# Each term of q and k stored once, and returned to its rows in pieces of 4 and 8 KB

## The chip, the cores and the metric

The kernel runs on all eight cores of one Trainium2 chip. Each core works through 8 of the 64 sequences, alone. The metric is the device time in microseconds of the slowest core; three runs of the kernel before gave 173.03, 174.29 and 174.11, median 174.11.

## The reference

Two decoder layers on x (64 sequences of 128 tokens, 128 features), with a context of 120 tokens for each sequence and one mask (1 x 1 x 128 x 120). Each step adds to x:

```
x = x + L0_attn(layernorm(x))                  # long convolution (FFT), gelu, gate, linear
x = x + L0_xattn(layernorm(x), ctx, ctx, mask) # 16 heads of 8 dimensions, softmax over 120 tokens
x = x + L0_ffn(layernorm(x))                   # low rank, gelu
x = x + L1_attn(layernorm(x))                  # self attention on one projection
x = x + L1_xattn(layernorm(x), ctx, ctx)       # linear attention, layernorm at its end
x = x + L1_ffn(layernorm(x))                   # FP4 blocks of 16, silu gate
```

The change lies in L0_xattn, whose core is

```
Q, K, V = (split_heads(t @ w.T + b) for t, w, b in ((q, w_q, b_q), (k, w_k, b_k), (v, w_v, b_v)))
scores = jnp.einsum('bhqd,bhkd->bhqk', Q, K) / np.sqrt(HD)
scores = jnp.where(mask == 0, -1e9, scores)
out = jnp.einsum('bhqk,bhkd->bhqd', jax.nn.softmax(scores, axis=-1), V)
```

## The kernel before

A core takes its 8 sequences as 4 groups (G) of 2 sequences, 256 columns (W). Each engine has a list of steps in the table ORDER, written `step.indices`, which fixes its instruction order by hand; PE's entries also carry the PSUM bank. Semaphores tie the lists together. SP issues nearly all DMAs, in its list's order, and waits in that order too.

For L0_xattn, the 16 heads stand as 8 pairs. Q and K are split into three bf16 terms, high, mid and low. ACT casts the high term (`query_high`), POOL subtracts (`query_left`), ACT casts the mid term (`query_mid`), POOL makes the low one (`query_low`); `key_high` to `key_low` do so for each half of the keys (4 sequences, 512 columns). A scalar product of 8 dimensions becomes one of 48 rows for a head: 8 dimensions times 6 pairs of terms. For that, `q6` and `k6` hold 96 rows (2 heads of a pair x 8 dimensions x 6 terms) and the pairs one after the other along a row; in `k6` the rows of the other head are zero. As the terms come out of the projection with a dimension of a head in each of 128 rows, they go through DRAM: `store_keys` and `store_queries` write each term once for every row that needs it (`s_k`, `s_q`: [128, 6, 1024] bf16), and `place_keys` and `place_queries` read them back into their rows, in pieces of 512 B.

With both placed, PE forms for each group 8 times a product (`peaks.gbi`, L622 and L626) whose row maxima DVE takes (`nm`, L1001). Their negatives, in two bf16 terms, are turned, stored (`s_n`) and placed as rows 96 to 99 of `q6`; in `k6` these rows hold ones and zeros, written by `place_ones`, a DMA on ACT's queue from a small tile that DVE's `head_ones` makes. `scores.gbi` (L645, L649) then multiplies 100 rows, ACT takes the exponential, `weigh` applies the values.

Ahead of that stands the convolution of L0_attn: `taps_sum`, `spectra`, `inverse`, `gates`, `mixes`, `finals`; and behind it the FFN and layer 1, one group after another, interleaved.

Of the kernel before, what the change touches and what calls it, by code (L numbers as in the profile page):

```python
# [49 lines left out]
def run(engine, stages, banks=None):  # L50


    for step in ORDER[engine].split():
# [9 lines left out]
        keys.0@0 keys.1@1 taps_sum@2 taps_spectrum@3 any_rows@2 spectra.0@0 turn0.0@3 spectra.1@4 turn0.1@5  # L63
        spectra.2@6 turn0.2@0 inverse.0@7 spectra.3@2 gates.0@7 mixes.0@5 inverse.1@6 inverse.2@0 finals.0@6
        gates.1@2 mixes.1@0 gates.2@6 mixes.2@2 turn0.3@0 finals.1@6 inverse.3@2 finals.2@6 turn1.0@0 mixes.3@5
        queries.0@0 gates.3@6 values.0@2 values.1@0 turn1.1@7 turn1.2@3 pen_turn@4 queries.1@7 queries.2@3
        kv_rows.0@7 kv_rows.1@6 kv_rows.2@5 finals.3@4 kv_rows.3@3 peaks.000@4 peaks.001@0 values.2@2
        peaks.002@1 peaks.003@7 peaks.010@0 kv_sums.0@4 peaks.011@1 values.3@7 turn1.3@6 peaks.012@0 peaks.013@1
        peaks.100@6 queries.3@0 kv_sums.1@4 peaks.101@2 peaks.102@1 peaks.103@6 turn_shifts.0@3 peaks.110@5
        peaks.111@4 peaks.112@3 peaks.113@7 peaks.200@6 peaks.201@5 peaks.202@1 peaks.203@4 peaks.210@3  # L70
        peaks.211@0 peaks.212@7 peaks.213@6 scores.000@5 scores.001@2 scores.002@1 scores.003@5 scores.010@4
        scores.011@2 scores.012@3 scores.013@0 turn_shifts.1@4 weigh.00@5 peaks.300@3 peaks.301@6 peaks.302@5
        weigh.01@0 peaks.303@6 peaks.310@3 peaks.311@5 peaks.312@0 turn_raw.00@4 turn_raw.01@2 scores.100@6
        turn_shifts.2@7 peaks.313@1 scores.101@4 turn_on.00@6 turn_on.01@2 scores.102@7 scores.103@3
        scores.110@6 scores.111@2 project.0@7 scores.112@3 weigh.10@1 scores.113@3 scores.200@2 scores.201@1
        scores.202@3 scores.203@7 turn_shifts.3@2 weigh.11@6 scores.210@2 scores.211@7 turn2.0@6 scores.212@3
        scores.213@2 turn_raw.10@7 rank.0@6 weigh.20@3 ffn_hidden.0@6271 turn_raw.11@0 weigh.21@5 turn_on.10@2
        scores.300@0 lows.0@3 turn_on.11@2 scores.301@1 scores.302@5 project.1@2 ffn_out.0@3 turn_raw.20@7
        turn_raw.21@2 scores.303@6 scores.310@0 scores.311@1 scores.312@5 scores.313@7 weigh.30@2 turn_on.20@5
        turn_on.21@1 turn2.1@0 weigh.31@7 turn3.0@5 project.2@1 turn_raw.30@2 features.0@5 turn_raw.31@7  # L80
        energies.0@1 turn_on.30@2 turn_on.31@7 feature_rows.0@5 rank.1@0 project.3@7 turn_e.0@1
        ffn_hidden.1@2634 turn2.2@7 rank.2@7 self_out.0@1 turn2.3@6 ffn_hidden.2@7520 lows.1@3 rank.3@6
        ffn_out.1@7 ffn_hidden.3@6354 lows.2@2 lows.3@6 turn_weight.0@4 ffn_out.2@2 turn_weight.1@5 turn4.0@3
        turn_weight.2@6 ffn_out.3@7 lin_queries.0@2 turn3.1@7 turn_weight.3@3 features.1@7 numerators.0@4
# [9 lines left out]
        phases.0 state_weights phases.1 phases.2 stats0.0 phases.3 moments0.0 phases.4 phases.5 exponents
        phases.6 phases.7 stats0.1 stats0.2 masks.0 masks.1 masks.2 moments0.1 moments0.2 oscillations stats0.3
        masks.3 shift0.0 shift0.1 masks.4 head_ones shift0.2 moments0.3 split_biases.0 split_biases.1 products.0
        shift0.3 y_cos.0 products.1 any_copy y_cos.1 products.2 y_cos.2 products.3 gating.0 split_biases.2
        add0.0 split_biases.3 stats1.0 moments1.0 gating.1 y_cos.3 gating.2 add0.1 shift1.0 stats1.1 moments1.1
        add0.2 stats1.2 moments1.2 shift1.1 split_biases.4 query_bias.0 shift1.2 table_step.00 table_step.01
        table_step.02 query_bias.1 query_bias.2 gating.3 pen_copy add0.3 stats1.3 moments1.3 peak.000 peak.001  # L100
        shift1.3 key_features.0 peak.002 peak.003 peak.010 peak.011 key_features.1 peak.012 peak.013
        key_features.2 peak.100 shifts.0 shift_rests.0 peak.101 query_bias.3 peak.102 peak.103 peak.110 peak.111
        peak.112 peak.113 peak.200 peak.201 peak.202 table_step.03 peak.203 shifts.1 peak.210 peak.211
        shift_rests.1 peak.212 peak.213 table_step.04 shifts.2 table_step.05 shift_rests.2 peak.300 peak.301
        table_step.06 peak.302 table_step.07 peak.303 invert_sums.00 invert_sums.01 normalize.00 peak.310
        normalize.01 table_step.08 table_step.10 peak.311 peak.312 peak.313 add1.0 stats2.0 table_step.11
        table_step.12 table_step.13 table_step.14 shifts.3 table_step.15 shift_rests.3 moments2.0 table_step.16
        table_step.17 table_step.18 table_step.20 table_step.21 table_step.22 apply2.0 table_step.23
        key_features.3 invert_sums.10 normalize.10 table_step.24 table_step.25 table_step.26 table_step.27
        invert_sums.11 normalize.11 add1.1 stats2.1 add2.0 moments2.1 stats3.0 invert_sums.20 invert_sums.21  # L110
        normalize.20 normalize.21 moments3.0 apply2.1 shift3.0 add1.2 stats2.2 invert_sums.30 invert_sums.31
        normalize.30 normalize.31 moments2.2 energy_max.0 table_step.28 apply2.2 add1.3 invert.0 stats2.3
        moments2.3 apply2.3 self_add.0 stats4.0 add2.1 moments4.0 stats3.1 moments3.1 shift4.0 shift3.1 add2.2
        stats3.2 add2.3 stats3.3 moments3.2 moments3.3 shift3.2 query_features.0 denominators.0 shift3.3
        reciprocals.00 reciprocals.01 energy_max.1 ratios.00 ratios.01 stats4b.0 invert.1 moments4b.0 self_add.1
        shift4b.0 energy_max.2 stats4.1 moments4.1 energy_max.3 lin_add.0 shift4.1 stats5.0 moments5.0 invert.2
        self_add.2 shift5.0 stats4.2 invert.3 moments4.2 self_add.3 stats4.3 shift4.2 x_peaks.0 query_features.1
        moments4.3 denominators.1 x_scales.0 reciprocals.10 reciprocals.11 ratios.10 shift4.3 ratios.11
        query_features.2 x_inverses.0 denominators.2 stats4b.1 reciprocals.20 moments4b.1 reciprocals.21
        ratios.20 ratios.21 shift4b.1 x_adding.0 query_features.3 stats4b.2 denominators.3 moments4b.2  # L120
        reciprocals.30 reciprocals.31 shift4b.2 ratios.30 lin_add.1 ratios.31 stats5.1 moments5.1 stats4b.3
        lin_add.2 moments4b.3 shift5.1 stats5.2 moments5.2 shift4b.3 x_peaks.1 x_scales.1 shift5.2 x_inverses.1
        x_peaks.2 x_scales.2 lin_add.3 x_inverses.2 stats5.3 moments5.3 x_adding.1 gating5.00 shift5.3
        h_peaks.00 x_adding.2 h_scales.00 h_inverses.00 x_peaks.3 gating5.01 x_scales.3 h_peaks.01 x_inverses.3
        h_scales.01 h_inverses.01 h_adding.00 gating5.10 x_adding.3 h_peaks.10 h_scales.10 h_adding.01
        gating5.11 gating5.20 h_peaks.11 h_inverses.10 h_peaks.20 h_scales.11 gating5.21 h_scales.20
        h_inverses.11 h_inverses.20 h_peaks.21 gating5.30 h_scales.21 h_inverses.21 h_adding.10 gating5.31
        h_adding.11 h_peaks.30 h_adding.20 h_peaks.31 h_taking.20 h_scales.30 down_add.0 h_inverses.30
# [1545 lines left out]
```

## Time and profile before

| | |
|---|---|
| median of three runs | 174.11 us |
| the profiled execution | 174.95 us |
| its slowest core (core 4), first to last instruction | 173.2 us |
| cores, shortest to longest | 166.3 to 173.2 us |
| busy: PE, DVE, ACT, POOL | 138.1, 124.3, 121.4, 80.1 us |
| DMA | 14584 packets, 10.83 MB, 13670 packets under 2 KB |

Times of rows are microseconds from the start of the span on core 4. Busy time of an engine is only worth something where the chain of waits runs through it; what a DMA costs is seen where an engine idles until it lands. A line number names a line of the kernel before.

### The profile page before, as it was taken

What the parts mean: (1) busy time and instruction counts of PE and PEld (TensorE: products, weight loads), DVE (VectorE), ACT (ScalarE), POOL (GpSimd) and SP (SyncE); (2) the same over time, 40 slices, a digit from 0 to 9 for tenths busy, and PEclk for the clock granted to TensorE, in tenths of its full rate; (3) what the DMA queues carried; (4) which work ended last, traced back from release to release, by engine and by line L of the source; (5) the groups of instructions that cost most, each with busy time, mean ns of one, the idle gap of its engine ahead of it and who ended that gap; (6) DMA issues with size and microseconds to landing.
All of it is one profiled execution on the core that took longest, in us unless ns stands there. A gap on an engine that the chain in (4) does not pass through costs nothing.

```text
span 173.2 us, 3356 instructions; the slowest of 8 cores (166.3 to 173.2 us)
## 1 busy us (share of the span) xinstructions
PE 138.1 (80%) x1078; PEld 98.0 (57%) x1078; DVE 124.3 (72%) x406; ACT 121.4 (70%) x309; POOL 80.1 (46%) x125
## 2 busy tenths in 40 slices
PE   0098998894929999999999979698886467984973
PEld 0037887662717666777687643586764243553763
DVE  0763999742935997986562863686899978899780
ACT  8737576886433274488999799988976397868551
POOL 8234796999200300013011163404365768899900
PEclk9999999999996999999999999999999969999699
DMA  3898328068589150000000000000000000000011
GB/s 119 150 277 325 87 74 170 13 199 237 147 187 146 35 149 16 4 9 6 6 0 4 2 0 4 0 0 0 6 0 0 0 0 0 0 2 2 30 34 62
DMA packets 14584, 10.83 MB, mean 63 GB/s; under 512 B 1605, under 2 KB 13670, under 8 KB 14566
## 3 DMA queue, kind: packets, MB, share of 16 engines
q1 hardware_dynamic: 14434, 10.48, 23.7%
q10 hardware_dynamic: 132, 0.13, 0.6%
q8 instruction: 9, 0.15, 0.4%
q14 instruction: 9, 0.07, 0.2%
HBM read 6.74 MB, written 3.74 MB: 60 GB/s over the span
## 4 chain that ended last, share of the span: by engine, by line
PE 46%; DVE 17%; ACT 17%; DMA 8%; issue 7%; POOL 2%; SPq 1%; DVEq 0%; POOLq 0%
PE bank L664 5%; PE bank L645 4%; PE bank L649 4%; PE bank L522 4%; DMA all_keys<-in_all_keys 3%; DVE nm L1001 3%; DMA q<-s_q 3%; ACT xn L280 3%; DVE wide L975 3%; PE bank L622 3%; PE bank L846 3%; PE bank L626 2%; PE bank L594 2%; PE bank L505 2%; PE bank L826 2%
## 5 line engine op out<-in xcount | busy, mean ns | idle before, releaser
L270 POOL TENSOR_TENSOR n_rs<-n_mv,neg_half 128x2 f32<-128x2 f32 x28 | 20.0, 719 | 57.6 <-DVE n_mv L265 56.3
L1001 DVE TENSOR_REDUCE nm<-bank 128x4 f32<-128x480 f32 x32 | 19.3, 650 | 8.6 <-PE bank L626 8.6
L280 ACT ACTIVATE xn<-x,n_nb,n_rs 128x128 f32<-128x128 f32 x40 | 17.5, 492 | 7.3 <-DVE n_nb L274 7.3
L1302 ACT ACTIVATE probs<-bank 120x512 f32<-120x512 f32 x32 | 16.7, 614 | 6.5 <-PE bank L649 6.2
L622 PE MATMUL bank<-pen,identb 128*128 128x480 bf16 x32 | 12.3, 383 | 5.9 <-issue 3.2
L826 PE MATMUL bank<-guT,xT 128*128 128x352 f32 x32 | 12.3, 527 | 4.8 <-ACT dnT L1370 3.3
L957 DVE TENSOR_TENSOR x<-bank,x 128x256 f32<-128x256 f32 x12 | 5.0, 420 | 12.6 <-PE bank L690 7.0
L257 DVE BATCH_NORM_STATS2 n_st<-x 128x6 f32<-128x128 f32 x48 | 11.4, 279 | 2.8 <-DMA x<-in_x 2.5
L649 PE MATMUL bank<-q,k 100*128 100x128 bf16 x128 | 12.4, 218 | 0.0
L626 PE MATMUL bank<-k,q 96*128 96x240 bf16 x64 | 12.3, 274 | 0.0
L645 PE MATMUL bank<-penT,identb 128*128 128x512 bf16 x32 | 12.2, 381 | 0.1
L649 PEld LDWEIGHTS bank<-q,k 100*128 100x128 bf16 x128 | 9.9, 97 | 3.9
L826 PEld LDWEIGHTS bank<-guT,xT 128*128 128x128 f32 x32 | 6.6, 220 | 9.0 <-issue 4.7
L1221 ACT COPY xT<-bank 128x256 f32<-128x256 f32 x24 | 8.6, 368 | 3.8 <-PE bank L505 3.6
L1455 POOL TENSOR_TENSOR x<-x,all_rows 128x256 f32<-128x256 f32 x12 | 9.2, 784 | 4.1 <-ACT xn L280 2.1
L522 PE MATMUL bank<-xT,all_late 128*128 128x256 f32 x24 | 7.5, 402 | 2.9 <-ACT xT L1221 2.8
L846 PE MATMUL bank<-dnT,hT 128*128 128x128 f32 (+1 forms) x48 | 7.3, 299 | 2.5 <-ACT hT L1386 2.5
L505 PE MATMUL bank<-all_first,xn 128*128 128x128 f32 x40 | 8.1, 286 | 1.4 <-ACT xn L280 1.2
L594 PE MATMUL bank<-all_keys 128*128 128x512 f32 x2 | 2.1, 1142 | 8.8 <-DMA all_keys<-in_all_keys 8.8
L626 PEld LDWEIGHTS bank<-k,q 96*128 96x128 bf16 x64 | 6.5, 101 | 4.0 <-issue 0.6
L664 PE MATMUL bank<-probs,vbd 120*32 120x128 f32 x256 | 8.6, 276 | 0.0
L846 PEld LDWEIGHTS bank<-dnT,hT 128*128 128x128 f32 (+1 forms) x48 | 6.5, 209 | 3.2 <-issue 2.3
(235 smaller groups left out, 410.5 us busy)
## 6 DMA issues: line engine op xcount, KB each, us to landing
k<-s_k SPq DMA_DIRECT2D x8, 192.0 KB, 6.5
q<-s_q SPq DMA_DIRECT2D x4, 384.0 KB, 6.1
all_late<-in_all_late SPq DMA_DIRECT2D x1, 883.0 KB, 10.1
s_k<-k SPq DMA_DIRECT2D x2, 384.0 KB, 5.0
s_q<-q SPq DMA_DIRECT2D x4, 192.0 KB, 3.2
x<-in_x SPq DMA_DIRECT2D x4, 128.0 KB, 4.5
s_k<-k SPq DMA_DIRECT2D x2, 256.0 KB, 4.9
s_q<-q SPq DMA_DIRECT2D x4, 128.0 KB, 2.9
```

What stands on the lines that cost most here:

```text
L270: pool.tensor_tensor(self.rs[:, g, :], self.mv[:, g, :, 1], self.half[:], ALU.pow).then_inc(self.rstd_ready, 1)
L280: last = act.activation(out[:, b, :], x[:, b, :], ACT.Identity, bias=self.nb[:, g, b:b + 1], scale=self.rs[:, g, b:b + 1])
L522: columns.mark(pe.matmul(out[:, 0:W], weight, value, start=True, stop=True), what, g)
L622: pe.matmul(out[:, 0:4 * LC].rearrange("p (h k) -> p h k", h=4), identb[:], pen[:].unsqueeze(1).broadcast_to([P, 4, LC]), start=True, stop ...
L626: last = pe.matmul(out[:, 2 * t * LC:2 * (t + 1) * LC].rearrange("p (h k) -> p h k", h=2), q6[0:PR, g, pair, b * L:(b + 1) * L], k6[0:PR, ...
L645: pe.matmul(out[:].rearrange("p (h q) -> p h q", h=4), identb[:], penT[:].unsqueeze(1).broadcast_to([P, 4, P]), start=True, stop=False)
L649: last = pe.matmul(out[:, at:at + P], k6[0:NR, g, h // 2, h % 2, b * P:(b + 1) * P], q6[0:NR, g, h // 2, b * L:(b + 1) * L], start=False, ...
L664: last = pe.matmul(out[32 * t:32 * t + 32, half_ * P:(half_ + 1) * P], vbd[:, j, 32 * h:32 * h + 32], probs[:, j % 2, h, :], start=(two_ = ...
L826: pe.matmul(out[:, 0:IN], xT[:, g, b * P:(b + 1) * P], guT[:, i, :], start=True, stop=True).then_inc(gu_made, 1)
L846: last = pe.matmul(out[:, b * P:(b + 1) * P], hT[0:n, j % 2, f, :], dnT[0:n, f, :], start=(f == 0), stop=(f == 2))
L1001: dve.tensor_reduce(nm[:, g, b, :, 2 * i:2 * i + 2].rearrange("p j s -> p s j"), banks.of["peak", u][:, 0:4 * LC].rearrange("p (s j k) -> ...
L1302: act.activation(probs[:, j % 2, 4 * i:4 * i + 4, :].rearrange("p h q -> p (h q)"), banks.of["score", u][0:LC, :], ACT.Exp, scale=float(HD ...
```

## The change

What is done with the terms: the columns of the query and key weights are sorted on the host so that the projection gives the 128 rows in the order dimension (16: both heads of a pair) times pair (8). A term is stored once ([16 dimensions, 8 pairs x columns] in DRAM) and a row of `q6` or `k6` is then one piece: 8 pairs x 256 columns = 4 KB of q, 8 pairs x 512 columns = 8 KB of k. `k6` changes its layout to [row, half, head of the pair, pair, 512 columns]. A key placement of one half becomes 12 transfers (6 pairs of terms x 2 heads) of 8 rows; a query placement of one group becomes 3: the high term to 48 rows (three copies of 16, read by a broadcast of size 3), the mid term to 32 (two copies), the low term to 16. The shifts of a group go back in one transfer of 4 rows x 4 KB, the three rows of parts in one. The rows of ones come by a load from an input (`heads`), on SP's queue, 4 rows x 2 halves x 16 KB.

```
-                at, m = (0, 3, 5)[n], 3 - n
-                sp.dma_start(k_dram[:, at:at + m, i * H2:(i + 1) * H2],
-                             k3[:, i, n].unsqueeze(1).broadcast_to([P, m, H2])).then_inc(k_stored, 16)
+                sp.dma_start(k_dram[i, n].rearrange("d (s w) -> (d s) w", w=H2), k3[:, i, n]).then_inc(k_stored[n], 16)
+
+            def place_keys(i, t):
+                n = KEY_TERMS[t]
+                sp.wait_ge(k_stored[n], 16 * (i + 1))
+                if i > 0:
+                    sp.wait_ge(k_placed, 2 * 16 * TERMS * i)
+                if t == 0:
+                    sp.wait_ge((k_zeroed, k_copied)[i], 4)
+                for j in range(2):
+                    at = (2 * t + j) * HD
+                    sp.dma_start(k6[at:at + HD, i, j].rearrange("d s w -> d (s w)"),
+                                 k_dram[i, n, j * HD:(j + 1) * HD]).then_inc(k_placed, 16)
...
-                src = bass.AP(q_dram.tensor, q_dram.offset + g * W,
-                              [[B * L, PR], [PR * B * L, PAIRS], [1, W]])
-                sp.dma_start(q6[0:PR, g], src).then_inc(q_placed[g % 2], 16)
+                sp.dma_start(q6[2 * HD * at:2 * HD * (at + m), g].rearrange("p s w -> p (s w)"),
+                             q_dram[g, n].unsqueeze(0).broadcast_to([m, 2 * HD, PAIRS * W])).then_inc(q_placed[g % 2], 16)
...
-            def place_ones():
-                act.wait_ge(ones_ready, 1)
-                act.dma_start(k6[PR:NR].rearrange("p g s j w -> p (g s) (j w)"),
+            def load_ones():
+                sp.dma_start(k6[PR:NR].rearrange("p i j s w -> p i (j s w)").bitcast(F32),
+                             A["heads"].unsqueeze(1).broadcast_to([4, 2, PAIRS * H2])).then_inc(ones_placed, 16)
...
-        keys.0@0 keys.1@1 taps_sum@2 taps_spectrum@3 any_rows@2 spectra.0@0 turn0.0@3 spectra.1@4 turn0.1@5
+        taps_sum@0 turn0.0@1 taps_spectrum@0 spectra.0@2 keys.0@0 spectra.1@3 any_rows@2 spectra.2@1 inverse.0@0
...
-        query_high.2 key_mid.1 query_mid.1 query_mid.2 value_copy.0 value_copy.1 key_values.0 apply1.3
+        query_high.1 query_high.2 xT1.3 query_mid.1 key_values.0 key_values.1 query_mid.2 value_copy.0
```

All five tables of ORDER are written anew. Line numbers after the change are some 9 to 15 higher.

PE, the beginning of its list (all_keys holds the key weights and half of the context; L594 and, after, L603 are the key products; L552 and L561 the spectra). Before:

```order
L594 MATMUL bank<-all_keys 128x512 [waits keys_loaded]
L594 MATMUL bank<-ctx_last,all_keys 128x512 [waits keys_loaded,ctx_loaded]
L529 MATMUL bank<-wk,probs 128x128 [waits states_ready,weights_made]
L536 MATMUL bank<-taps,all_first 128x128 [waits taps_ready,first_loaded]
L536 MATMUL bank<-taps,all_first 128x128
L581 MATMUL bank<-all_first,any_w 128x128 [waits masks_ready,taps_ready]
L552 MATMUL bank<-xn,all_first 128x256 [waits n0_normed,first_loaded,k_high]
L552 MATMUL bank<-xn,all_first 128x256
```

After:

```order
L538 MATMUL bank<-wk,probs 128x128 [waits states_ready,weights_made]
L514 MATMUL bank<-all_first,xn 128x128 [waits n0_normed,first_loaded]
L514 MATMUL bank<-all_first,xn 128x128
L545 MATMUL bank<-taps,all_first 128x128 [waits taps_ready,first_loaded]
L545 MATMUL bank<-taps,all_first 128x128
L561 MATMUL bank<-xn,all_first 128x256 [waits n0_normed,first_loaded]
L561 MATMUL bank<-xn,all_first 128x256
L603 MATMUL bank<-all_keys 128x512 [waits keys_loaded,spec_ready]
L561 MATMUL bank<-xn,all_first 128x256 [waits n0_normed]
```

Both key products stood first; the first now stands behind the first spectrum, the second 30 rows further down.

SP, from the first key placement to the first placement of q (k is `k6`, q the tiles `q3` and `q6`). Before:

```order
L1549 DMA k<-s_k 48x8x256 [waits k_stored,k_copied,k_zeroed]
L1549 DMA k<-s_k 48x8x256 x3
L1586 DMA b_parts<-b_part 1x16x24 [waits pool_steps,dve_steps]
L1586 DMA b_parts<-b_part 1x16x24 x2
L1557 DMA s_q<-q 128x256 [waits q_high]
L1557 DMA s_q<-q 128x2x256 [waits act_steps]
L1557 DMA s_q<-q 128x3x256 [waits pool_steps]
L1536 DMA s_k<-k 128x3x512 [waits k_stored,k_high]
L1557 DMA s_q<-q 128x256 [waits q_high]
L1565 DMA q<-s_q 96x8x256 [waits q_stored_even]
```

After, from the same placement on (the store of half 0's low term and three more pairs of its transfers stand between this and the next piece):

```order
L1539 DMA s_k<-k 128x512 [waits k_high]
L1526 DMA all_late<-in_all_late 128x1766
L1539 DMA s_k<-k 128x512 [waits act_steps]
L1550 DMA k<-s_k 8x4096 [waits k_zeroed,k_high_stored]
L1550 DMA k<-s_k 8x4096
L1550 DMA k<-s_k 8x4096 [waits k_high_stored]
```

and where q of group 0 comes in:

```order
L1582 DMA b_parts<-b_part 3x1x384 [waits pool_steps,dve_steps]
L1557 DMA s_q<-q 128x256 [waits q_high]
L1550 DMA k<-s_k 8x4096 [waits k_low_stored]
L1550 DMA k<-s_k 8x4096
L1557 DMA s_q<-q 128x256 [waits act_steps]
L1557 DMA s_q<-q 128x256 [waits pool_steps]
L1539 DMA s_k<-k 128x512 [waits k_high_stored,k_high]
L1564 DMA q<-s_q 48x1x2048 [waits q_high_stored]
L1564 DMA q<-s_q 32x1x2048 [waits q_mid_stored]
L1564 DMA q<-s_q 16x2048 [waits q_low_stored]
L1539 DMA s_k<-k 128x512 [waits k_mid_stored,act_steps]
```

Four key transfers became twelve, the last two behind the first store of q; one placement of q became three, each waiting for its own term, and a store of the second half of k went ahead of them. The load of all_late now waits behind the first key store.

SP, the second half of k and q of group 1. Before:

```order
L1536 DMA s_k<-k 128x512 [waits k_low]
L1565 DMA q<-s_q 96x8x256 [waits q_stored_odd]
L1565 DMA q<-s_q 96x8x256 [waits q_placed_even,q_stored_even]
L1549 DMA k<-s_k 48x8x256 [waits k_stored]
L1549 DMA k<-s_k 48x8x256 x3
```

After, from the last of eight key transfers on:

```order
L1550 DMA k<-s_k 8x4096 [waits k_placed,k_mid_stored]
L1550 DMA k<-s_k 8x4096
L1557 DMA s_q<-q 128x256 [waits q_high_stored,q_high]
L1557 DMA s_q<-q 128x256 [waits q_mid_stored,act_steps]
L1539 DMA s_k<-k 128x512 [waits k_low_stored,k_low]
L1557 DMA s_q<-q 128x256 [waits q_low_stored,pool_steps]
L1557 DMA s_q<-q 128x256 [waits q_high_stored,q_high]
L1564 DMA q<-s_q 48x1x2048 [waits q_high_stored]
L1564 DMA q<-s_q 32x1x2048 [waits q_mid_stored]
L1564 DMA q<-s_q 16x2048 [waits q_low_stored]
```

The second half of k was issued behind the queries of groups 1 and 2; now its first eight transfers go ahead of group 1's stores, and wait for all of the first half to have landed (k_placed).

## Rows read from the trace of the kernel before

**Rows 1.** The chain of waits, 0 to 70 us: start us, us, what.
```profile
3.29 5.50 DMA all_keys<-in_all_keys
...
8.83 3.78 PE bank L594 x4
...
31.58 0.49 DVE one L995
...
34.80 2.34 DMA s_q<-q
...
37.16 5.48 DMA q<-s_q
...
42.89 0.36 PE bank L622
...
48.06 3.25 issue
...
54.80 0.66 DVE nm L1001
...
60.95 0.37 PE bank L645
```

**Rows 2.** Timeline of PE, 40 to 61 us: start, us, engine, line, operation, [idle before <-releaser].
```profile
42.89 0.36 PE L622 MATMUL bank<-pen,identb 128*128 128x480 bf16 x1 [2.57 <-DMA q<-s_q]
...
51.30 0.53 PE L622 MATMUL bank<-pen,identb 128*128 128x480 bf16 x1 [3.25 <-issue]
...
57.42 0.37 PE L622 MATMUL bank<-pen,identb 128*128 128x480 bf16 x1
```

**Rows 3.** Tile nm, the row maxima on DVE: duration ns min/median/max.
```profile
L1001 DVE TENSOR_REDUCE nm<-bank x32: 643/650/660, 43.5 to 73.7; 128x4 f32<-128x480 f32 x32
```

**Rows 4.** Stretches: PE, PEld, DVE, ACT, POOL busy, clock, DMA share, GB/s.
```profile
54.80:60.95 6.15, 6.09 (x44) 3.95 (x43) 6.15 (x12) 1.75 (x7) 1.34 (x2) 1.00 0.27 63
...
61.00:98.00 37.00, 36.90 (x520) 26.96 (x521) 26.59 (x88) 28.84 (x68) 4.14 (x5) 1.00 0.08 20
```

**Rows 5.** DMA packets: window 62:66, queue 10 of the page, window 81.5:84.
```profile
DMA packets 784, 0.39 MB, mean 98 GB/s; under 512 B 16, under 2 KB 784, under 8 KB 784
...
q10 hardware_dynamic: 132, 0.13, 0.6%
...
DMA packets 72, 0.02 MB, mean 7 GB/s; under 512 B 72, under 2 KB 72, under 8 KB 72
```

**Rows 6.** DMA rates, windows 13:16, 19.3:21.1, 62:66 and 24.6:31.4, in this order.
```profile
DMA packets 334, 1.07 MB, mean 358 GB/s; under 512 B 30, under 2 KB 141, under 8 KB 334
...
q1 hardware_dynamic: 334, 1.07, 98.9%
...
DMA packets 41, 0.04 MB, mean 23 GB/s; under 512 B 0, under 2 KB 41, under 8 KB 41
...
GB/s 0 0 0 0 0 0 0 0 0 0 10 15 56 67 128 102 118 77 82 251 328 343 333 364 353 343 323 241 133 118 82 51 15 0 0 0 0 0 0 0
...
GB/s 0 0 0 0 0 0 36 42 51 214 178 211 313 316 265 238 169 151 96 112 51 9 36 136 187 238 259 223 223 238 211 136 54 21 57 93 45 18 0 0
```

**Rows 7.** Timeline of POOL, 31 to 38 us: the low term of q, group 0.
```profile
33.77 0.67 POOL L1476 TENSOR_TENSOR q<-two,q 128x256 bf16<-128x256 f32 x1
```

**Rows 8.** Timeline of SP's DMA issues, 24 to 65 us.
```profile
24.64 1.88 SPq L1549 DMA_DIRECT2D k<-s_k  x4
...
31.29 2.36 SPq L1586 DMA_DIRECT2D b_parts<-b_part  x3
...
57.92 1.46 SPq L1579 DMA_DIRECT2D q<-s_n  x2
```

**Rows 9.** Waits of SP: us in total, times, longest.
```profile
SPq L1536 <- POOL k L1468: 2.9, 1, 2.9
```

**Rows 10.** DMA issues of window 56.7:57.9: KB each, us from issue to landing.
```profile
s_q<-q SPq DMA_DIRECT2D x1, 64.0 KB, 1.7
```

More of the change, by code:

```diff
@@ L68 @@
[L68 to L72, printed above, removed]
@@ L93 @@
-    "vector": """
[L94 to L114, printed above, removed]
-        reciprocals.00 reciprocals.01 energy_max.1 ratios.00 ratios.01 stats4b.0 invert.1 moments4b.0 self_add.1
[L116 to L128, printed above, removed]
-        h_scales.31 h_inverses.31 h_adding.21 h_taking.21 down_add.1 h_adding.30 h_taking.30 h_adding.31
-        h_unscaling.30 h_taking.31 h_unscaling.31 down_add.2 down_add.3""",
@@ new lines @@
+        taps_sum@0 turn0.0@1 taps_spectrum@0 spectra.0@2 keys.0@0 spectra.1@3 any_rows@2 spectra.2@1 inverse.0@0
+        spectra.3@2 gates.0@0 mixes.0@3 inverse.1@1 turn0.1@0 turn0.2@3 turn0.3@2 finals.0@1 gates.1@3 mixes.1@0
+        inverse.2@1 inverse.3@0 mixes.2@1 turn1.0@4 gates.2@5 queries.0@2 mixes.3@3 gates.3@1 keys.1@2
+        pen_turn@3 finals.1@5 finals.2@1 finals.3@4 kv_rows.0@5 kv_rows.1@2 kv_rows.2@4 turn1.1@3 values.0@1
+        turn1.2@0 queries.1@6 queries.2@3 peaks.000@0 turn1.3@6 peaks.001@7 peaks.002@3 peaks.003@6 peaks.010@0
@@ L178 @@
+        place_shifts.0 load_gu_high place_queries.30 place_queries.31 place_queries.32 store_shifts.1
+        place_shifts.1 store_shifts.2 place_shifts.2 store_shifts.3 place_shifts.3 store.0 store.1 store.2
+        store.3""",
 }
@@ L648, in scores @@
                     at = (h % 4) * P
[L649 removed]
+                    keys_at = (g % KB) * W + b * P
+                    last = pe.matmul(out[:, at:at + P], k6[0:NR, g // KB, h % 2, h // 2, keys_at:keys_at + P],
                                      q6[0:NR, g, h // 2, b * L:(b + 1) * L], start=False, stop=(h % 4 == 3))
@@ L1272, in query_high @@
                 if g >= 2:
-                    act.wait_ge(q_stored[g % 2], 48 * (g // 2))
+                    for stored in q_stored:
+                        act.wait_ge(stored, 16 * (g - 1))
                 act.copy(q3[:, g % 2, 0], one[:, g]).then_inc(q_high, 1)
@@ L1584, in place_parts @@
                 sp.wait_ge(*pool_own.done("parts_zeros"))
-                for i in range(3):
-                    sp.dma_start(parts[i:i + 1, :], part[:, i, :]).then_inc(parts_placed, 16)
+                sp.dma_start(parts[0:3, :], part[:]).then_inc(parts_placed, 16)
             def store(g):
```

277 lines of the change are left out of this document (152 added, 125 removed).

## The prediction

> **What bounds the kernel now.** I read the chain of waits first [rows 1]. Up to 43 us it is one thread: the load of the key weights, the key products on PE, the convolution, then q of group 0 through its split into three bf16 terms, its store and its placement; the first maximum product, peaks.000, starts at 42.89 when that placement lands. The PE timeline [rows 2] shows the two stalls on placements: 2.57 us before peaks.000 and 3.25 us before peaks.100 (51.30). peaks.200 at 57.42 does not wait. From there DVE's row maxima bound the chain: 32 of them at 650 ns [rows 3], and scores.000 starts at 60.95 [rows 1]. After that PE is busy 36.90 of 37 us until 98 [rows 4]. So whatever is late at scores.000 stays late, and the case is decided by when four placements land: q of groups 0, 1 and 2 and the second half of k.
>
> **Where the placements run.** The closing packets show how many DMA engines a transfer used. The 96-row placement left 784 packets: 96 x 8 = 768 pieces of 512 B and 16 others. The load of ones to 4 rows left 132: 128 pieces of 1 KB and 4. Two 4-row placements of shifts left 72: 64 pieces of 256 B and 8 [rows 5]. So 96 rows ran on 16 engines, 4 rows on 4. The new key placement has 8 rows of 8 KB, and I take 8 engines with one piece each. The query copies have 48, 32 and 16 rows, read with an outermost size of 3, 2 and none; no row shows that form. It could be 16 engines (96 pieces of 4 KB, 6 an engine) or 3, 2 and 16 (engine 0 then gets 16 + 16 + 1 = 33 pieces). I take 3, 2 and 16, because the 4-row transfers followed their outermost size; 16 is the other bound.
>
> **What a piece costs.** Low end: with all engines 98.9% busy they moved 358 GB/s [rows 6], 22.4 GB/s each, so 0.18 us for 4 KB and 0.37 us for 8 KB. High end: while the load of ones ran alone, four engines together wrote rows 96 to 99 at 23 GB/s [rows 6], a quarter of four engines' rate. If four neighbouring rows are held to that, the 8-row key transfer (two sets of four, one piece on each engine) takes 32 KB / 23 GB/s = 1.42 us. The ones row is the nearest: same tile of keys, one engine a row, four rows side by side. But its source was four rows too, so the price could be a price of reading. I take 1.42 us for keys and 0.18 us for a query piece (one engine writes one row, nothing beside it at a third of that rate). Against small pieces the trace says little: the 96-row placement with 512 B pieces held up to 364 GB/s [rows 6], no less than the long pieces.
>
> The Trainium skill, "SBUF — State Buffer", Door 1, says that DMA bandwidth follows the number of ports reached, that four neighbouring partitions share one and that +32 is the same port. The trace agrees with 23 GB/s on four rows beside the page's 27.6. By its 27.2 GB/s and its +32 the rival of shared rows 32 apart, below, would come to 191.
>
> **The change part by part** (clock of the profiled execution, 174.95 us, 0.84 above the median of the three runs).
>
> 1. *Early order.* k's load goes behind the x loads, and both key products leave the place ahead of taps_sum; the first returns between spectra.0 and spectra.1, the second behind gates.3. They took 3.78 us there and their load landed at 8.79 [rows 1]; one of two (1.9 us) is paid inside the spectra, where DVE's products are the chain. I take 1.6 us of gain at query_bias.0, between 0.4 (if spectra wait for it in full) and 2.3. q0's low term, 34.44 before [rows 7], is ready at 32.85.
> 2. *Keys, half 0.* Before: 4 transfers, issued from 24.64 in 1.88 us [rows 8], first bytes a microsecond later by the slices of [rows 6]. Now 12, the first waiting for the high term alone, no longer for POOL's low one (2.9 us of wait [rows 9]), but the 883 KB of all_late go ahead: 22.5. At 1.42 us each the engines 0 to 7 are taken from 23.5 to 40.5. By the low end 12 x 0.37 = 4.4 us; SP's issues (0.47 us each) set 5.6.
> 3. *q of group 0.* Stores of 64 KB land in 1.7 us when alone [rows 10]; here half of their pieces queue behind the keys on engines 0 to 7 and land about 41. The three copies follow: 33 pieces x 0.18 = 6.0 us on engine 0, to 47.5, plus half a microsecond: peaks.000 at 48, 5 later than before.
> 4. *Keys, half 1, first eight, and q of group 1.* SP issues these eight before q1's stores, and they wait for half 0 to have landed: 42.5 to 53.9 on engines 3 to 7 (engines 0 to 2 are in q0's copies and catch up alone on their rows). q1's terms, ready near 41, are stored behind them, landing at 55; 1 us to the first piece, 6.0 of copies, 0.5: peaks.100 at 62.5, 11 later.
> 5. *Last four key transfers and q of group 2.* 5.7 us and 6.0 us on engine 0 behind q1: 73.7 if nothing overlaps, 69.5 if engines 3 to 7 take their keys beside the query copies. Middle 71.5: peaks.200 14 later. Eight maxima as before: scores.000 at 75.
> 6. *Behind that.* PE has no idle time to absorb it [rows 4]. I give back 1 us: DVE has by then finished all earlier maxima.
> 7. *The rest at nothing.* The load of ones moves from ACT's queue to SP's: 128 KB on four engines, 5.7 us at 23 GB/s, in the stretch before the key stores; it can hold the first of them by a microsecond or two (in the upper end). DVE loses two small operations. One placement of parts for three frees SP 1.5 of its 2.36 us, and one placement of shifts for two 0.7 of 1.46 [rows 8]; no product waits for either. The loads of two table halves move behind shifts; DVE's table steps move to when the maxima are through, inside the time that the late scores leave free. If placements were fast that would cost up to 1 us.
>
> Sum: 174.95 + 14 - 1 = 188, against the median **187**. Its own range is 178 (key pieces at half the price) to 192 (no overlap in step 5).
>
> **Rivals.**
>
> *All 16 engines take each transfer (the other side).* Then a key transfer is 64 KB at 358 GB/s, 0.2 us, and a group of q 1.1 us. q0's low term (32.85) is in DRAM by 34.7 and its copy lands at most 4 us later: peaks.000 at 38.7, peaks.100 at 45.4 without a stall, and DVE's 24 maxima at 650 ns put scores.000 at 56.2, 4.7 before today's. 174.95 - 4.7 - 0.84 = 169.4. It holds as long as q0's last copy lands within 8 us of that 34.7; beyond, peaks.000 is later than 42.89. For it: half as many bytes are stored and everything is issued earlier. Against it: the packet counts of [rows 5]. Chance 0.15.
>
> *Few engines, each at its own rate.* Keys are done near 30, q0's copies start at 34.5 and take 6.0: peaks.000 at 41.1, 1.8 early; but q1's low term comes 2 us later than before (the value and key-value products go ahead of it), eight key transfers stand ahead of its stores, and its copies take 6 more: peaks.100 at 51.2, peaks.200 at 58, peaks.300 at 66.2 with fewer scores before it. Lag 2 to 3: 177. For it: the one slow transfer to few rows [rows 6] also read from few; no row shows a load from DRAM slowed by its rows. Chance 0.18.
>
> *Keys slow, query copies on 16 engines.* q0 1.1 us behind the keys: peaks.000 at 43.5; q1 stored at 55, placed at 57.6; the last four keys 5.7 us: scores.000 near 67.5, 6.6 late: 181. Chance 0.12. The Trainium skill, "DMA: Bandwidth & Descriptors", Rules for kernel authors, says that a leading zero-stride broadcast of c copies holds the DMA to at most c engines; by that this case is out and the sum stays 187. No run so far shows it.
>
> *Nothing measurable.* The copies are slow but the early gain pays for it, within 1% (1.74 us, about what these runs can tell from no change): 174. Against it, peaks.100 and peaks.200 have no slack of 4 us to give. Chance 0.09.
>
> *The forecast, and rows 32 apart share as neighbours do.* Then engines 0 and 2 of the first query copy (rows 0 to 15 and 32 to 47) move 131 KB at 23 GB/s, 5.7 us in place of 2.9, and that twice on the path (groups 0 and 1): 193. Chance 0.08.
>
> *The forecast itself:* 0.38.
>
> **How the numbers follow.** The likeliest is 187. Faster by over 1%: the first rival and a little of the even one, 0.16. Same: 0.09. Slower: 0.38 + 0.18 + 0.12 + 0.08 less a remainder, 0.75. The range from 172 to 193 leaves out the first rival (0.15) and little above.
>
> **What the changed profile would show.** Packet counts: a key transfer of 8 pieces with 8 closing packets (forecast), or 16 engines with smaller pieces. The landing of k's 64 KB transfers: about 1.4 us apart (forecast), 0.4 to 0.5 apart (own rate). The 48-row copy of q: 5 us and more, against 2.5 on 16 engines. PE idle before peaks.000, peaks.100, peaks.200 named after q or k from DRAM, together 15 us and more; SP waiting for stored terms. query_bias.0 near 30. DMA's mean busy share between 24 and 60 below a half with the engines' rate low. If PE enters peaks.100 before 48, the forecast is wrong, and it fell at the engines (closing packets) or at the price of a piece (spacing of landings).

## The result and the profile after

The changed kernel takes **191.56 us** (median of six runs, 189.21 to 192.73) against 173.78 for the kernel before beside it: 1.0988 times as long, 95% interval 1.0904 to 1.1072. The forecast was 187 and its range 172 to 193.

The page of the profile after (times of its rows are on core 7, its slowest): busy time of each engine, then, in 40 slices of 4.73 us, PE's busy share and granted clock and the DMA rate, and the packets.

```profile
span 189.3 us, 3398 instructions; the slowest of 8 cores (186.3 to 189.3 us)
...
PE 141.7 (75%) x1078; PEld 100.4 (53%) x1078; DVE 127.4 (67%) x404; ACT 122.0 (64%) x309; POOL 79.4 (42%) x125
...
PE   0079999907945893799999998969787839676764
...
PEclk9999999975795799699999999999998766999999
DMA  5961853432441143000000000000000000000011
GB/s 118 201 183 31 179 191 80 112 94 83 83 112 63 57 125 78 8 3 7 5 10 0 3 2 0 3 0 0 0 2 3 0 0 0 0 0 3 0 59 55
DMA packets 6330, 9.26 MB, mean 49 GB/s; under 512 B 1324, under 2 KB 4816, under 8 KB 6112
```

8254 packets and 1.6 MB fewer are moved, and the engines' busy times are within a few us of before. The loss is idle time between 32 and 80 us, and TensorE at its lower clock there: the slices granted 0.5 to 0.7 lie among or behind slices in which PE was idle or 30 to 70% busy. By stretches, with columns as in [rows 4] (the two behind the engines are PE's granted clock and the DMA share):

```profile
24.00:32.00 8.00, 7.82 (x45) 5.65 (x44) 6.20 (x18) 5.79 (x15) 4.60 (x6) 1.00 0.42 130
32.00:44.00 12.00, 5.85 (x34) 3.93 (x33) 3.98 (x20) 5.06 (x13) 6.53 (x10) 0.83 0.40 100
44.00:59.00 15.00, 10.18 (x50) 6.90 (x50) 6.62 (x13) 7.74 (x25) 5.09 (x16) 0.73 0.37 91
59.00:69.50 10.50, 9.94 (x54) 6.22 (x55) 7.95 (x15) 1.00 (x4) 0.67 (x1) 0.77 0.26 77
69.50:80.00 10.50, 6.14 (x62) 4.18 (x65) 5.19 (x14) 3.87 (x8) 0.00 (x0) 0.88 0.21 60
```

Where it idles stands in PE's timeline, the lines that answer to [rows 2]: the first maximum product of groups 0, 1, 2 and 3.

```profile
43.99 0.56 PE L631 MATMUL bank<-pen,identb 128*128 128x480 bf16 x1 [5.72 <-DMA q<-s_q]
...
59.08 0.56 PE L631 MATMUL bank<-pen,identb 128*128 128x480 bf16 x1 [4.87 <-issue]
...
66.00 0.36 PE L631 MATMUL bank<-pen,identb 128*128 128x480 bf16 x1 [0.48 <-DVE nm L1006]
...
76.89 0.36 PE L631 MATMUL bank<-pen,identb 128*128 128x480 bf16 x1 [4.36 <-issue]
```

Before, two waits stood here, 2.57 and 3.25 us, and group 3 had none; now they are 5.72, 4.87 and 4.36. The chain of waits says on what: q of group 0 is ready earlier (`one` at 29.16, before 31.58), but from the last issue of its copies to their landing 8.67 us pass against 5.48 for the one placement of before.

```profile
29.16 0.50 DVE one L1000
...
31.51 2.86 DMA s_q<-q
...
35.08 8.67 DMA q<-s_q
...
54.21 4.87 issue
```

SP's timeline shows the second half of it (start, us from the first to the end of the last of the group):

```profile
33.11 2.44 SPq L1564 DMA_DIRECT2D q<-s_q  x3
35.65 0.36 SPq L1539 DMA_DIRECT2D s_k<-k  x1
36.12 8.74 SPq L1550 DMA_DIRECT2D k<-s_k  x8
44.96 1.50 SPq L1557 DMA_DIRECT2D s_q<-q  x2
...
48.43 1.90 SPq L1564 DMA_DIRECT2D q<-s_q  x3
```

The eight key transfers that took 8.74 us to issue were held up by one wait: six had gone by 38.82, and the last two stood until 44.14 for the key store of 35.65 (SP's waits: three on s_k, the longest 5.2 us). That store landed after 8.5 us; in e1 below, where the copies run on 16 engines, the same store takes 2.0. Group 1's first store, whose high term was there at 38.53, stood on SP behind the waiting key transfers until 44.96.

The other two terms of group 1 came late by another way. ACT's list has the copy of `turn1.3` ahead of `query_mid.1`, and PE's list has `turn1.3` behind peaks.000, so ACT too waited for q of group 0:

```profile
45.41 0.37 ACT L1226 COPY xT<-bank 128x256 f32<-128x256 f32 x1 [6.18 <-PE bank L514]
45.68 0.41 ACT L1284 CAST q<-two 128x256 bf16<-128x256 f32 x1
```

The mid term was there at 46.09 and the low one at 46.84 (in e1, with the same lists, 39.70 and 40.45), so without SP's wait the copies of group 1 would still have gone only after 46.84. While q of group 0 is copied, 35 to 43.8 us, the DMA queue looks like this (share of 16 engines; KB and us to landing of the issues):

```profile
DMA  0000097426997123729525532754233010111101
GB/s 0 0 19 19 37 149 149 93 74 224 368 284 130 74 74 112 224 51 200 102 19 75 93 74 37 186 112 112 75 112 112 37 75 37 61 42 65 61 28 79
...
q1 hardware_dynamic: 339, 0.85, 40.3%
...
s_k<-k SPq DMA_DIRECT2D x1, 128.0 KB, 8.5
```

At its end one or two of the 16 engines are busy. In the packet records the 4 KB pieces run two at a time from 40.3 us on, and the last one alone until 43.3: a transfer read as [3][16] and one as [2][16] run out on two engines and then one.

### The profile page after: what moved, and what is told of

It is laid out like the page before. It is cut to its first block, busy times and chain, and to the rows that moved or that the text cites. A ratio compares the mean times of both kernels' runs of the same rounds, so it can differ in the third digit from the quotient of the medians.

```text
span 189.3 us, 3398 instructions; the slowest of 8 cores (186.3 to 189.3 us)
## 1 busy us (share of the span) xinstructions
PE 141.7 (75%) x1078; PEld 100.4 (53%) x1078; DVE 127.4 (67%) x404; ACT 122.0 (64%) x309; POOL 79.4 (42%) x125
## 2 busy tenths in 40 slices
DMA packets 6330, 9.26 MB, mean 49 GB/s; under 512 B 1324, under 2 KB 4816, under 8 KB 6112
## 4 chain that ended last, share of the span: by engine, by line
PE 44%; ACT 14%; DVE 13%; POOL 10%; issue 9%; DMA 8%; SPq 1%; DVEq 0%; POOLq 0%; ACTq 0%
PE bank L631 5%; PE bank L675 5%; DMA q<-s_q 5%; PE bank L635 4%; PE bank L655 4%; PE bank L531 4%; PE bank L660 4%; POOL k L327 3%; PE bank L514 3%; ACT xn L290 2%; DMA x<-in_x 2%; POOL k L353 2%; PE bank L724 2%; POOL k L345 2%; DMA s_q<-q 2%
## 5 line engine op out<-in xcount | busy, mean ns | idle before, releaser
L1006 DVE TENSOR_REDUCE nm<-bank 128x4 f32<-128x480 f32 x32 | 20.0, 654 | 22.1 <-PE bank L635 21.1
L631 PE MATMUL bank<-pen,identb 128*128 128x480 bf16 x32 | 14.4, 451 | 15.4 <-issue 9.2
L635 PE MATMUL bank<-k,q 96*128 96x240 bf16 x64 | 14.5, 316 | 0.0
L631 PEld LDWEIGHTS bank<-pen,identb 128*128 128x128 bf16 x32 | 3.6, 113 | 17.3 <-issue 16.0
L635 PEld LDWEIGHTS bank<-k,q 96*128 96x128 bf16 x64 | 7.4, 116 | 5.9 <-issue 3.2
L1476 POOL TENSOR_TENSOR q<-two,q 128x256 bf16<-128x256 f32 x4 | 2.7, 668 | 17.6 <-ACT q L1284 17.6
L675 PE MATMUL bank<-probs,vbd 120*32 120x128 f32 x256 | 9.5, 294 | 0.0
L341 DVE SCALAR_TENSOR_TENSOR k<-k,q 128x352 f32<-128x352 f32 (+1 forms) x12 | 8.1, 676 | 1.3 <-ACT q L337 1.1
```

The costliest lines, as they stand in the source:

```text
L631: pe.matmul(out[:, 0:4 * LC].rearrange("p (h k) -> p h k", h=4), identb[:], pen[:].unsqueeze(1).broadcast_to([P, 4, LC]), start=True, stop ...
L635: last = pe.matmul(out[:, 2 * t * LC:2 * (t + 1) * LC].rearrange("p (h k) -> p h k", h=2), q6[0:PR, g, pair, b * L:(b + 1) * L], k6[0:PR, ...
L675: last = pe.matmul(out[32 * t:32 * t + 32, half_ * P:(half_ + 1) * P], vbd[:, j, 32 * h:32 * h + 32], probs[:, j % 2, h, :], start=(two_ = ...
L1006: dve.tensor_reduce(nm[:, g, b, :, 2 * i:2 * i + 2].rearrange("p j s -> p s j"), banks.of["peak", u][:, 0:4 * LC].rearrange("p (s j k) -> ...
```

## The experiments

Theory F: the copies of 48 and 32 rows run on 3 and 2 engines because their outermost size is 3 and 2, and what queues behind them on those engines is late. Theory K: rows that stand side by side are written slowly, which makes the 8-row key transfers dear. Theory O: the new order lists are what costs. The kernel before ran beside all of them (medians 174.41 to 174.88), and each ratio is to it.

**Every copy a transfer of its own** (`e1_q_on_16`).

```
-                sp.dma_start(q6[2 * HD * at:2 * HD * (at + m), g]..., q_dram[g, n].unsqueeze(0).broadcast_to([m, 2 * HD, PAIRS * W]))
+                for c in range(at, at + m):
+                    sp.dma_start(q6[2 * HD * c:2 * HD * (c + 1), g]..., q_dram[g, n])
```

> The changed kernel, but each query copy is a transfer of its own (16 rows of 4 KB; six a group in place of three). Theory F (few engines: the copies of 48 and 32 rows run on 3 and 2 engines, one piece behind the other, and stores queue behind them there): 16 engines carry one piece each, a group's copies land within 3 to 4 us, peaks.000 starts at 38 to 40, the stalls ahead of peaks.100 and peaks.300 shrink below 2 us; 172 to 178 us. Theory O (the new order of the steps is what costs): 187 to 193. Theory K (four neighbouring rows are written at 23 GB/s, 1.4 us for a key transfer): the keys stay slow, 181 to 187.

176.41 us, 1.0145 (1.0072 to 1.0218) of the kernel before: 15 of the 18 us are gone with the lists untouched, and SP issues three transfers more a group. PE's timeline: the wait ahead of peaks.000 is gone, and peaks.300 has none. The one ahead of peaks.100 is left, so the expected fall below 2 us came true for group 3 alone.

```profile
38.00 0.37 PE L631 MATMUL bank<-pen,identb 128*128 128x480 bf16 x1
...
50.29 0.56 PE L631 MATMUL bank<-pen,identb 128*128 128x480 bf16 x1 [4.82 <-issue]
...
57.49 0.36 PE L631 MATMUL bank<-pen,identb 128*128 128x480 bf16 x1 [1.52 <-DMA q<-s_q]
```

**The keys' second half behind q** (`e2_keys_behind`). On SP the six steps `place_keys.1` (two transfers each) move behind `place_queries.22`.

```
 store_keys.11
-place_keys.10 place_keys.13 place_keys.15 place_keys.11
 store_queries.10 store_queries.11
 ...
 store_queries.22
-place_keys.14 place_keys.12
 place_queries.21 place_queries.22
+place_keys.10 place_keys.13 place_keys.15 place_keys.11 place_keys.14 place_keys.12
```

> The changed kernel with the twelve transfers of the keys' second half moved on SP behind the queries of group 2, as they stood before. Theory O (on SP the key transfers and their wait for the stored mid term hold up the stores of group 1): peaks.100 by 52 and 174 to 180 us. Theory F: SP is free sooner, but the copies still take 6 us and more of engine 0 and peaks.200 now waits for the keys: 184 to 190.

192.27 us, 1.093 (1.083 to 1.1029). peaks.100 is 4.6 us earlier than in the changed kernel, and peaks.200 waits 7.28 us for the keys instead:

```profile
54.52 0.56 PE L621 MATMUL bank<-pen,identb 128*128 128x480 bf16 x1 [2.80 <-issue]
...
67.47 0.56 PE L621 MATMUL bank<-pen,identb 128*128 128x480 bf16 x1 [7.28 <-DMA k<-s_k]
```

With the keys out of SP's way the high term of group 1 is stored at 39.20, but its mid term is there only at 44.32, since ACT's copy of `turn1.3` still waits for peaks.000. SP's order alone moves the wait and does not remove it; O fails in this form, and so does F's forecast of a small gain.

**The changed movement in the old lists** (`e3_old_order`). All five tables of the kernel before, each placement replaced by its parts, the load of ones behind `load_early`.

```
 store_keys.00 ...
-place_keys.0
+place_keys.00 place_keys.03 place_keys.05 place_keys.01 place_keys.04 place_keys.02
 ...
-place_queries.0
+place_queries.00 place_queries.01 place_queries.02
```

> The changed data movement (single stores, 8-row and 48/32/16-row placements, ones by a load) in the order lists of the kernel before. Theory F: the placements carry the loss with them, 184 to 192. Theory O: 173 to 177.

188.23 us, 1.0804 (1.0731 to 1.0876), as F expected: most of the loss goes with the movement. How much of it is the copies and how much the keys, e6 tells.

**The old movement in the new lists** (`e4_new_order`). The kernel before with the tables of the change; `place_keys.0` stands ahead of `place_parts`, `place_queries` where its third part stood.

```
 store_keys.12 store_queries.12 store_queries.20
-place_queries.10 place_queries.11 place_queries.12
+place_queries.1
```

> The data movement of the kernel before (terms stored three, two and one times, placements of 48 and 96 rows in pieces of 512 B) in the changed order lists. Theory F: the early order's gain stays, 170 to 175. Theory O: 185 to 192.

182.29 us, 1.0441 (1.0346 to 1.0535), between the two. It does not isolate the lists: with each term stored up to three times, SP waits for the key stores until 30.9 and the parts behind them come late. In the new lists, and not in the old, the product that needs the parts stands ahead of the query products of groups 1 and 2, so the high term of group 1 is begun at 43.35 (35.77 in the kernel before) and peaks.100 waits:

```profile
PE bank L664 <- DMA b_parts<-b_part: 3.2, 1, 3.2
PE bank L516 <- issue: 2.9, 1, 2.9
```

So the new lists suit the quick stores of the change and not the old ones. The early gain was missing as well (`one` at 31.65); why is open.

**What is left: stores behind keys** (`e5_q_on_16_keys_split`). e1, and on SP four of the second half's key transfers ahead of group 1's stores, four behind its copies, four behind group 2's stores.

```
 store_keys.11 place_keys.10 place_keys.13
-place_keys.15 place_keys.11
 store_queries.10 ...
 place_queries.10 place_queries.11 place_queries.12
+place_keys.15 place_keys.11
 store_queries.21 place_queries.20 store_queries.22 place_keys.14 place_keys.12
```

> The query copies on 16 engines, and of the keys' second half only four transfers ahead of group 1's stores, four behind its copies, four behind the stores of group 2 (SP's list alone is changed). If what is left of the loss is group 1's stores queueing behind eight key pieces on engines 0 to 7 (the high store took 5.15 us to land there), they land in 2 to 3, peaks.100 starts at 46 to 48 in place of 50.3 and scores.000 at 57 to 58.5: 172.5 to 175 us. If the rest lies in the later order of the steps (scores.000 already stands at 60.8 with the keys ahead, against 60.9 in the kernel before, and the end is 2 us later): 175 to 177 us.

180.17 us, 1.0267 (1.0195 to 1.0339), worse than e1. peaks.100 came to 46.85 as forecast, but the same pieces then stood ahead of group 2's copies: 5.84 us of idle PE ahead of peaks.200 (56.86) in place of 1.52. Neither expectation of the time holds.

**Old lists with copies on 16 engines** (`e6_old_order_q_on_16`). e3 with e1's edit.

> The new data movement with query copies on 16 engines in the order lists of the kernel before (SP: all twelve key transfers of a half at the place of the four). If the copies on few engines were the whole loss, 173 to 176 us. If the 8-row key transfers cost by themselves, twelve SP issues and 8 engines in place of four issues and 16, peaks.200 waits for them as in the old order without the spread copies: 177 to 183 us.

182.51 us, 1.0459 (1.0413 to 1.0504), at the upper end of the second expectation: beside e3, spreading the copies takes off 6 us in the old lists, and the 8-row key transfers cost by themselves. Here the keys' second half stands alone behind q, and shows its price: SP has issued all twelve by 54.28, and PE waits for them until 61.91.

```profile
PE bank L521 <- DMA k<-s_k: 8.7, 1, 8.7
```

The DMA rate from 52 to 60 us:

```profile
GB/s 41 0 82 123 123 0 0 123 164 41 0 123 164 41 0 82 205 54 28 82 287 123 0 41 123 164 0 0 123 164 41 0 82 205 41 0 82 205 41 0
DMA packets 258, 0.64 MB, mean 80 GB/s; under 512 B 121, under 2 KB 185, under 8 KB 185
```

80 GB/s with little but keys in the queue. In the packet records the 96 pieces of 8 KB take 9.7 us from the first to the last, median 842 ns each, 0.8 us a transfer, between the two bounds of the forecast (0.37 and 1.42). In the changed kernel the pieces had taken 309 ns at best and 369 to 477 in the median. Other traffic is not the difference: in e1 the first 64 pieces of the second half, with stores about, have a median of 829 ns.

**Rows 6 apart** (`e7_rows_6_apart`, `e8_old_order_rows_6_apart`, `e9_keys_split_rows_6_apart`: e1, e6 and e5 with this edit).

```
-                    at = (2 * t + j) * HD
-                    sp.dma_start(k6[at:at + HD, i, j]...
+                    at = j * HD * TERMS + t
+                    sp.dma_start(k6[at:at + HD * TERMS - TERMS + 1:TERMS, i, j]...
-                    sp.dma_start(q6[2 * HD * c:2 * HD * (c + 1), g]...
+                    sp.dma_start(q6[c:c + 2 * HD * TERMS - TERMS + 1:TERMS, g]...
```

> As the query copies on 16 engines, but a transfer's rows stand 6 apart in the tiles of q and k (row = 6 x dimension + pair of terms) in place of side by side; the same bytes, pieces, engines and order. Twelve key transfers alone took 9.5 us with pieces of 0.83 us in the run in the old order, where one engine's own rate gives 0.31. If rows side by side are what slows them (theory K with a smaller price), pieces fall to 0.31 to 0.45 us, group 1's high store lands in 2 to 3 us in place of 5.15, peaks.100 starts at 46 to 48.5, scores.000 at 57 to 59: 172 to 175 us. If it is the 8 engines or the reading from DRAM, pieces stay near 0.8 us: 176 to 177.

> The same rows 6 apart in the old order lists with query copies on 16 engines, where PE waits 8.7 us for the twelve key transfers ahead of peaks.200. Rows side by side: the twelve land in 5 to 6 us behind their first issue, peaks.200 at 57 to 58, 176 to 179 us. Engines or reading: 182 to 183.

> Rows 6 apart, with the key transfers of the second half split in three places of SP's list. Rows side by side: q of group 2 no longer queues behind slow key pieces (5.84 us of PE idle ahead of peaks.200), which starts at 52 to 54, scores.000 at 57 to 59: 172 to 175 us. Engines or reading: 179 to 181.

179.39 (1.0248, 1.021 to 1.0286), 181.87 (1.0392, 1.0339 to 1.0445) and 183.65 us (1.048, 1.043 to 1.053): by time all three look like "engines or reading". The pieces say the opposite. In the packet records of e8 the second half's 96 pieces have a median of 454 ns against 842 in e6, and nine in ten are under 552 against 858. What the pieces gave, SP took: an issue with rows 6 apart costs 0.67 us of its time against 0.36. The twelve issues of the second half on SP's timeline in e6:

```profile
49.93 4.35 SPq L1440 DMA_DIRECT2D k<-s_k  x12
```

and in e8:

```profile
52.47 8.06 SPq L1440 DMA_DIRECT2D k<-s_k  x12
```

So rows 6 apart make the pieces faster (the 96 take 7.9 us in e8, at the pace of SP's issues, and 9.7 in e6), which speaks for the part of K that says neighbouring rows are slow, at 0.8 us a transfer and not 1.42; its remedy is no gain here. Rows side by side are not slow wherever they stand, though: in e2 the same twelve transfers, issued in 5.83 us and begun while the last of q's copies still hold some engines, take 7.4 us, median 467 ns. An explanation that fits all three is that eight engines which write eight neighbouring rows in step hold each other up, and no longer once some of them lag; no run shows it by itself. That the slower issues ate the gain is what SP's rows suggest; no run has fast pieces and fast issues.

**The copies stored** (`e10_copies_stored`), the cleanest pair.

```
-                sp.dma_start(q_dram[g, n]..., q3[:, g % 2, n])
+                sp.dma_start(q_dram[g, at:at + m].rearrange("c d (s w) -> (d s) c w", w=W),
+                             q3[:, g % 2, n].unsqueeze(1).broadcast_to([P, m, W]))
...
-                             q_dram[g, n].unsqueeze(0).broadcast_to([m, 2 * HD, PAIRS * W])
+                             q_dram[g, at:at + m].rearrange("c d f -> (c d) f")
```

> The changed kernel with one thing altered: the high and mid term of q are stored three and two times, copies behind one another, so that the same three placements of 48, 32 and 16 rows in pieces of 4 KB read an array whose outermost size is 48, 32 and 16 in place of 3, 2 and 16. Number of transfers, size of pieces, rows, and every list are those of the changed kernel; 192 KB more are stored for each group. Theory F (few engines through the outermost size of 3 and 2): 16 engines take them, the landing falls from 8.7 us to 3 or 4, 173 to 177 us. Theory P (too few or too large pieces): 187 to 192.

177.17 us, 1.0111 (1.0048 to 1.0173). Same number of transfers, same pieces, same rows, same lists, 192 KB more to store a group: 14 us faster. The issues of all four groups (KB, median us to landing), and the packets of the page:

```profile
q<-s_q SPq DMA_DIRECT2D x4, 192.0 KB, 3.4
...
q<-s_q SPq DMA_DIRECT2D x4, 128.0 KB, 2.9
...
q<-s_q SPq DMA_DIRECT2D x4, 64.0 KB, 3.2
...
DMA packets 7974, 10.05 MB, mean 57 GB/s; under 512 B 1432, under 2 KB 6460, under 8 KB 7756
```

The closing packets [rows 5] give the engines by count. A group's copies on 3, 2 and 16 engines close with 21 packets, three transfers on 16 with 48, 27 more; for four groups that is 108, and the packets under 512 B are 1432 here and 1324 in the changed kernel. In e1, six transfers on 16 would be 96, 300 more for four groups; its page has 1624. F is shown; P falls. What is left is the wait ahead of peaks.100, 4.58 us: SP's list puts eight key transfers ahead of group 1's stores (their pieces have a median of 869 ns here), and one of these stores takes 4.95 us to land behind them on the chain. At the last score product this kernel is 0.8 us behind the kernel before (91.62 and 90.80), at the end 2.1.

**Large pieces, all on 16 engines** (`e11_rows_by_head_old_order` in the old lists, `e12_rows_by_head_new_order` in the new). Rows sorted by head, term, dimension; a half of k returns by 2 transfers of 48 rows x 8 KB, a group of q by one of 96 rows x 4 KB; a term is stored by two stores of 64 rows, three, two or one times.

```
-                sp.dma_start(k6[at:at + HD, i, j]..., k_dram[i, n, j * HD:(j + 1) * HD])
+                sp.dma_start(k6[j * PR // 2:(j + 1) * PR // 2, i, j]..., k_dram[i, j].rearrange("t d f -> (t d) f"))
...
+                sp.dma_start(q6[0:PR, g]..., q_dram[g].rearrange("j t d f -> (j t d) f"))
```

> Order lists of the kernel before (ones by a load), large pieces with every transfer on 16 engines: rows sorted by head of the pair, term, dimension, so that a half of k returns in two transfers of 48 rows x 8 KB and a group of q in one of 96 rows x 4 KB; each term is stored three, two or one times, by two stores of 64 rows. SP has 6 stores more a half of k and 3 more a group of q, and 2 key placements fewer. If large pieces gain once all engines carry them, the stalls of 2.6 and 3.3 us ahead of peaks.000 and peaks.100 shrink: 170 to 174 us. If pieces of 512 B were no limit and the extra issues cost on SP (0.45 us each): 174 to 178.

> The same data movement in the changed order lists, where q of group 0 is ready 2.5 us earlier. If that early gain can be kept with placements on 16 engines: peaks.000 at 37 to 39, scores.000 at 55 to 58, 168 to 173 us. If SP's issues and waits eat it: 174 to 178.

180.54 (1.0343, 1.029 to 1.0396) and 185.34 us (1.0609, 1.055 to 1.0667): both expectations of a gain fail, and the times lie above the others too. The placement of 96 rows in 4 KB pieces lands in 4.5 us in the median (e11), in 512 B pieces it had taken 6.1; but SP now spends 3.71 us on the six stores of group 0, the last issue ends at 35.95, and the placement goes at 38.71 where it went at 37.16 before [rows 1]. SP's timeline of e11:

```profile
32.24 3.71 SPq L1451 DMA_DIRECT2D s_q<-q  x6
...
38.71 0.50 SPq L1459 DMA_DIRECT2D q<-s_q  x1
```

What else e11 loses (PE stands 5.65 us ahead of its peaks.100) was not taken apart. In e12 the placement goes at 40.04, and PE waits for q of groups 0 and 2 (its timeline):

```profile
43.83 0.56 PE L621 MATMUL bank<-pen,identb 128*128 128x480 bf16 x1 [5.63 <-DMA q<-s_q]
...
64.15 0.56 PE L621 MATMUL bank<-pen,identb 128*128 128x480 bf16 x1 [4.54 <-DMA q<-s_q]
```

No version beat the kernel before; e10 and e1 come nearest.

## Why the prediction held, and where its terms were off

The mechanism held for the copies of q and not for the keys. That the number was near is in good part luck: scores.000 came 5.6 us earlier than forecast, and behind it 8.6 us more were lost than forecast.

| point | forecast | measured | before |
|---|---|---|---|
| query_bias.0 (`one`) | 1.6 earlier | 29.16, 2.4 earlier | 31.58 |
| half 0 of the keys holds engines 0 to 7 until | 40.5 | 32.9 | |
| peaks.000 | 48 | 43.99 | 42.89 |
| peaks.100 | 62.5 | 59.08 | 51.30 |
| peaks.200 | 71.5 | 66.00 | 57.42 |
| scores.000 | 75 | 69.43 | 60.95 |
| behind it, by the spans | 1 us given back | 7.6 us more lost | |
| median, against 173.78 beside it | 187 | 191.56 | |

*Where the placements run* was right for q: 3, 2 and 16 engines, by e10. The Trainium skill, "DMA: Bandwidth & Descriptors", Rules for kernel authors, has the rule (a leading zero-stride broadcast of c copies confines the DMA to at most c engines); the pair of the changed kernel and e10 agrees, 108 closing packets apart and 8.67 us to landing against about 3. The rival in which all engines take each transfer gave peaks.000 at 38.7 and fell; e1, which builds it for q, has it at 38.00.

*Step 2 was mis-sized.* The key transfer was put at 1.42 us, the load of ones as nearest row. In the changed kernel the pieces ran at 0.3 to 0.5 us, and at 0.83 to 0.87 in e1, e6 and e10. So half 0 was hardly a part of the delay of q0 (its first 80 pieces were through at 29.7, the last 16 at 32.9, and the store of q's mid term landed at 34.4). What delayed q0 were the 33 pieces on engine 0 (6.0 us forecast; 5.2 by the 159 ns of a piece that ran undisturbed) and what shared those engines, 8.67 from the last issue. Whether the price of the ones was one of reading, as the prediction warned, no run tells, and none tells of rows 32 apart.

*Step 4* had the right order of events and two wrong links. Group 1's stores were not late because of slow key pieces, but because SP waited for a stored term of the keys whose store lay behind q's copies. And group 1's terms were not all ready near 41: the mid and the low one came at 46.09 and 46.84, because the in-order lists of PE and ACT passed the wait for q0 on. e2 takes away the first link alone, and peaks.100 still stands at 54.52.

*Step 6 was the wrong one.* It had no term for group 3, though its copies are as slow as the others: 4.36 us ahead of peaks.300. Beside e1, which has the same lists, the lag is 8.65 us at scores.000 (60.78 there), 14.73 at scores.100 (82.31 and 67.58) and 14.73 at the last score product (105.61 and 90.88): all of the growth lies around the first maxima of group 3. Of the 6.1 us, 4.36 are that wait; most of the rest is TensorE's clock, which fell to the lower of its two levels, 1.2 of 2.4 GHz, for 3.4 us behind it (granted 0.50 from 77.4 to 80.8), so that peaks.300 to scores.100 took 5.42 us and 3.86 in e1.

The clock had fallen twice before scores.000 too, to the same level from 39.9 to 50.1 and from 56.9 to 63.8 us, in or behind stretches in which PE was idle for half or a third of the time. Most of the maxima of groups 0 and 1 fell into it: a maximum product with its two heads takes 0.80 us there, 0.41 at the full clock. The prediction has no term for it.

*Step 7* held in that ones and shifts appear on no wait of PE. The rival of few engines at their own rate (177) had the price of the key pieces nearer, but let the copies hold up too little behind them: peaks.100 came 7.9 us later than it says.

## What to carry to other kernels

Before a transfer is made of fewer and larger pieces, look at its outermost size on both sides: a broadcast written as the leading dimension costs all engines but that many, and the stores and placements behind it queue on those few. Read which engines carry it (its closing packets, and slices that hold two or three pieces at a time) rather than its bytes: 1.6 MB fewer went with 18 us more here. And when every wait is on one in-order issuing queue, its issue time (0.36 to 0.67 us each) is a resource like any other: halving the piece time and nearly doubling the issue time came out even in the old lists (e6 and e8) and lost 3 us in the new (e1 and e7, e5 and e9). A late placement also travels along the other in-order lists: a small product placed behind the stalled one held up the next group's terms on ACT.

## What the runs showed of the hardware

- An 8-row transfer of 8 KB pieces on rows side by side moved 80 GB/s when twelve stood in the queue with little else (e6, 842 ns a piece), with rows 6 apart 454 ns a piece (e8); right behind q's copies, rows side by side too took 467 ns (e2). The Trainium skill, "SBUF — State Buffer", Door 1, says that four neighbouring partitions share a port; the fall with spread rows agrees, but 40 GB/s for four rows is above the 27.2 that the page gives a port. What let it exceed that (pieces of the next transfer on other rows, for one) is open.
- An issue of SP for rows 6 apart took 0.67 us (e8), for rows side by side 0.36 (e6).
- A store of 128 KB that lands in 2.0 us in e1 took 8.5 us in the changed kernel, behind two transfers on three engines: here a transfer was as late as the most loaded of its engines.
